# An edge-convolution kernel: picking, summing and ReLU matmuls regrouped, and 24 picked steps in place of 26

### What is the reference?

```python
xn = (x - mean) * rsqrt(var + 1e-5) * gamma + beta       # over the nodes
xi, xj = xn[dst], xn[src]
h = relu(concatenate([xi, xj - xi], -1) @ W1 + b1)       # 128 hidden
msg = h @ W2 + b2                                        # 64 channels
agg = segment_max(msg, dst, num_segments=N)              # empty ones: 0
out = layernorm(x + relu(agg))                           # over channels
```

### Which lines change?

The number of picked steps goes from 26 to 24. A picked tile takes the high and middle pieces as one 128-column matmul for each stream, and the low piece as one 64-column matmul for each stream that is added to the high piece's rows; the two halves of a stream's result go on as 128 rows into the hidden layer, where the weight is there twice. All tiles of a step now stand in one batch at the step's end. The matmul of sums takes both streams at once: 106 stationary columns and 129 moving ones (two streams' rows and one column of ones) in place of 42 and 65, and the parts that mix streams are not used. ReLU takes both streams in one instruction. Waits that others cover are left out, the order of the steps on the engines is shifted, and the last two windows are normed as one group in place of two.

```diff
-    AHEAD = 5
-    PICKED = 26
+    AHEAD = 6
+    PICKED = 24
...
-    GROUPS = [(w, w + WB) for w in range(0, LB, WB)] + [(LB, NW - 2), (NW - 2, NW - 1), (NW - 1, NW)]
+    GROUPS = [(w, w + WB) for w in range(0, LB, WB)] + [(LB, NW - 2), (NW - 2, NW)]
...
+                pool.wait_ge(y_ready, len(GROUPS))
                 for p in range(WB - 2, WB):
-                    pool.wait_ge(y_ready, LB // WB + p - WB + 4)
                     scatter(p)
...
+                def take_picked(k):
+                    act.wait_ge(segment_ps, picked.index(k) + 1)
+                    act.activation(xp, ps_g[:, :, :], ACT.Copy).then_inc(x_sb, 1)
...
-                    for h in range(2):
-                        act.activation(hid[:, k % 2, h, :], ps_h[:, h, :], ACT.Relu, bias=bias1[:, :]).then_inc(hid_sb, 1)
+                    act.activation(hid[:, k % 2, :, :], ps_h[:, :, :], ACT.Relu, bias=bias1[:, :]).then_inc(hid_sb, 1)
...
-                    for w in range(NPC):
-                        for h in range(2):
-                            last = pe.matmul(ps_g[h * C:(h + 1) * C, :], xtab[0:PN, w, t, :], oh[0:PN, n % NOH, h * GE:(h + 1) * GE],
-                                             start=(t == 0 and w == 0), stop=(t == TN - 1 and w == NPC - 1))
+                    for h in range(2):
+                        last = pe.matmul(ps_g[:, h, :], xtab[0:PN, t, 0:2, :].rearrange("p w c -> p (w c)"),
+                                         oh[0:PN, n % NOH, h * GE:(h + 1) * GE], start=t == 0, stop=t == TN - 1)
...
+                def narrow(n):
+                    for h in range(2):
+                        pe.matmul(ps_g[h * C:(h + 1) * C, h, :], xtab[0:PN, n % TN, 2, :],
+                                  oh[0:PN, n % NOH, h * GE:(h + 1) * GE], start=False, stop=False)
+
+                def select(n, upto):
+                    if n < upto and n % TN == 0:
+                        parts = (wide, narrow)
+                    else:
+                        parts = (narrow, wide)
+                    for m in range(n, upto):
...
+                        pe.wait_ge(oh_ready, m + 1)
+                        parts[0](m)
+                    for m in range(n, upto):
+                        parts[1](m)
...
                 def hidden_src(k):
-                    pe.wait_ge(x_sb, k + 1)
                     for h in range(2):
-                        last = pe.matmul(ps_h[:, h, :], w_xs[h * C:(h + 1) * C, :], xg[h * C:(h + 1) * C, k % 2, :],
-                                         start=False, stop=True)
+                        if k in picked:
+                            last = pe.matmul(ps_h[:, h, :], w_xs[:, :], xp[:, h, :], start=False, stop=True)
+                        else:
+                            last = pe.matmul(ps_h[:, h, :], w_xs[h * C:(h + 1) * C, :], xg[h * C:(h + 1) * C, k % 2, :],
+                                             start=False, stop=True)
                     last.then_inc(hid_ps, 1)
...
                     for t in range(TG):
-                        for h in range(2):
-                            last = pe.matmul(ps_acc[h * 64:h * 64 + SL, p * C1:(p + 1) * C1], pick[:, j % 2, t * 2 + h, :],
-                                             rows[:, j % 2, t * 2 + h, :], start=(i == 0 and t == 0),
-                                             stop=(i == WI - 1 and t == TG - 1))
+                        last = pe.matmul(ps_acc[0:ROWS, q * NR:(q + 1) * NR], pick_cols[:, j % 2, t, 0:ROWS], rows[:, j % 2, t, :],
+                                         start=(i == 0 and t == 0), stop=(i == WI - 1 and t == TG - 1))
```

More of the change, by code:

```diff
@@ L61, in edge_conv_program @@
     GT = -(-E // P)
-    ND = 8
+    ND = 6
+    NR = 2 * C + 1
+    CUTS = (0, 3, 5, WB)
     assert C == 64 and HID == P and S <= E < 2 * S and TILES == NB * SB and 0 < LR < TN and PN * TN <= N + SL and TN == 2 * TH - 1 and NW <= P
@@ L67, in edge_conv_program @@
     total = PICKED * TN
-    picked, fill, tiles, taken_at = [], [], 0, []
+    picked, fill, tiles = [], [], 0
     for k in range(NI):
@@ L72, in edge_conv_program @@
         want = total * max(k - 1, 0) // (NI - REST) - tiles
[L73 to L80, removed]
-    gathered = [k for k in range(NI) if k not in picked]
+        fill.append(max(0, min(want, 8, (len(picked) + 1) * TN - tiles, total - tiles)))
+        tiles += fill[k]
+    ahead = [min(total, max(sum(fill[0:k + 1]) + AHEAD, min(k + 1, 2) * NOH // 2)) for k in range(NI + 1)]
+    gathered = [k for k in range(NI) if k not in picked]
+    sub_of, sub_ends = {}, {}
+    for w in range(NW):
+        a = max(c for c in CUTS if c <= w % WB)
+        sub_of[w] = w % WB - a
+        if w % WB + 1 in CUTS:
+            sub_ends[w * WI + WI + 2] = (a, w % WB + 1)
     ends = {w1 * WI + 2: (n, w0 % WB, w0 % WB + w1 - w0) for n, (w0, w1) in enumerate(GROUPS)}
-    lone = [ends.pop(NI)[0:2], ends.pop(NI + 2)[0:2]]
     LAST = NI - 3
     first_step = [0] + [k + 1 for k in picked]
-    assert len(picked) == PICKED and tiles == total and picked[-1] < LAST and GROUPS[-3][1] * WI + 2 == NI - 2
+    assert len(picked) == PICKED and tiles == total and picked[-1] < LAST and GROUPS[-2][1] * WI + 2 == NI - 2
+    assert all(ahead[k] - NOH <= sum(fill[0:k]) for k in range(NI + 1)) and all(fill[k] == 0 for k in range(2))
     def sides(k):
@@ L166, in edge_conv_program @@
         runmax = sb("runmax", [P, 2, GE])
-        rows = sb("rows", [P, 2, TG * 2, C1])
+        rows = sb("rows", [P, 2, TG, NR])
         xwin = sb("xwin", [ROWS, WB, C])
@@ L224, in edge_conv_program @@
         ps_xt = [ps_x, ps_k]
-        ps_a = [ps_x, ps_m, ps_k, ps_r]
+        ps_a = [ps_x, ps_mr, ps_k, ps_g[:, 1, :]]
         ps_order = ps_acc[0:1, 0:1]
         node_keys_ps = ps_k[0:PN, :].bitcast(bf16)
[L228 to L232, removed]
+        ps_sum = ps_g[:, 0, 0:1]
+        ps_var = ps_g[:, 0, 1:2]
+        ps_bias = ps_g[:, 0, 2:3]
+        ps_slot = ps_mr[0:SR, 0:1]
+        ps_tail = ps_mr[0:ROWS, 0:WB + 1]
+        last_keys_ps = ps_acc[:, 0:TG * NW]
         ps_src = [ps_h[:, 0, :], ps_h[:, 1, :]]
@@ L351, in load_resets @@
                 s = w % NS
-                for h in range(2):
-                    sp.dma_start(rb[h * C:(h + 1) * C, s, :],
-                                 reset_dram[w:w + 1, h * WE:(h + 1) * WE].to_broadcast([C, WE])).then_inc(rst_in[s], 16)
+                pair = bass.AP(tensor=reset_dram.tensor, offset=w * 2 * WE, ap=[[WE, 2], [0, C], [1, WE]])
+                sp.dma_start(rb[:, s, :], pair).then_inc(rst_in[s], 16)
             table = a_dram[0:PN * TN, :, :].rearrange("(p t) w c -> p t (w c)", t=TN)
@@ L429, in _ @@
                         load_nodes(w // WB)
+                    if w >= WB and w % WB == 2:
                         store_nodes(w // WB - 1)
@@ L620, in norm_std, with take_x @@
                 def norm_std(n, c0, c1):
-                    act.wait_ge(end_step, n * ND + 7)
+                    act.wait_ge(end_step, n * ND + 5)
                     act.activation(norm[:, 3, c0:c1], norm[:, 2, c0:c1], ACT.Sqrt, bias=eps_col[0:ROWS, :], scale=1.0 / C).then_inc(end_std, 1)
[L624 to L632, removed]
+                def take_x(k):
+                    act.wait_ge(x_ps, gathered.index(k) + 1)
+                    act.activation(xg[:, k % 2, :], ps_x[:, :], ACT.Copy).then_inc(x_sb, 1)
@@ L654, in _ @@
                     if k + 1 in picked:
-                        act.wait_ge(segment_ps, picked.index(k + 1) + 1)
-                        act.wait_ge(hid_ps, k)
-                        act.activation(xg[:, (k + 1) % 2, :], ps_g[:, :], ACT.Copy).then_inc(x_sb, 1)
+                        take_picked(k + 1)
                     if 1 <= k <= 2:
@@ L666, in _ @@
                         last_piece(2 * k, *LAST_GROUPS[2 * k])
-                    window_onehot(k + 1)
+                    if k == 0:
+                        window_onehot(1)
+                    if k + 2 < NI:
+                        window_onehot(k + 2)
                     for g in range(2 * k, min(2 * k + 2, XG)):
@@ L683, in _ @@
                 hidden(NI - 1)
-                lone_square(0, lone[0][1])
                 take_rows(NI - 1)
-                lone_square(1, lone[1][1])
+                norm_square(*ends[NI + 2])
+                norm_std(*ends[NI + 2])
             with act.Else():
@@ L733, in _ @@
                 dve.tensor_copy(src_ix[:, 0, q0:q1, :], first_ix[:, q0:q1, :]).then_inc(src_ix_ready, 1)
-            dve.memset(rows[:, :, :, C:C1], 1.0).then_inc(ones_ready, 1)
+            dve.memset(rows[:, :, :, 2 * C:NR], 1.0).then_inc(ones_ready, 1)
             dve.memset(eps_col[:, :], EPS).then_inc(ones_ready, 1)
@@ L873, in node_onehot, with add_bias @@
                         take_nodes(n // TN)
[L874 to L879, removed]
-                    dve.tensor_scalar(oh[0:PN, n % NOH, :], node_keys_ps, n % TN + 0.5, None, ALU.is_equal).then_inc(oh_ready, 1)
```

(152 more changed lines are left out.)

75 lines of the change are left out of this document (28 added, 47 removed).

### What does the profiler show before the change?

One profiled execution on the slowest core, in us unless ns is written; L12 is line 12 of the kernel. 1 busy time (PEld: TensorE's weight loads), 2 busy tenths in 40 slices (PEclk: granted clock), 3 DMA queues, 4 the chain that ended last, 5 costly groups with the idle time before them and its releaser, 6 DMA issues.

```text
span 1736.4 us, 37345 instructions
## 1 busy us (share of the span) xinstructions
PE 1638.2 (94%) x14371; PEld 841.5 (48%) x14371; DVE 1221.1 (70%) x1958; ACT 958.4 (55%) x1313; POOL 1302.1 (75%) x1372
## 2 busy tenths in 40 slices
PE   4599999999999999999999999999999999999985
PEld 3254455454455545454554545554455544455442
DVE  5687776766776868777677777777687777777743
ACT  4565555555564565556556555655555565565553
POOL 7777777777777777777777777777777777777775
PEclk7699999999999999999999999999999999999996
DMA  7733324333342342343333333423524324324221
GB/s 177 218 90 92 85 53 118 89 83 98 80 97 73 83 120 66 78 105 82 89 99 82 90 78 84 116 70 77 125 68 104 79 71 100 98 53 118 66 73 14
DMA packets 134613, 158.04 MB, mean 91 GB/s; under 512 B 77736, under 2 KB 79717, under 8 KB 134404
## 3 DMA queue, kind: packets, MB, share of 16 engines
q1 hardware_dynamic: 89190, 110.79, 21.4%
q0 software_dynamic: 43952, 44.66, 14.2%
q10 hardware_dynamic: 1294, 0.20, 0.1%
HBM read 147.77 MB, written 9.39 MB: 91 GB/s over the span
## 4 chain that ended last, share of the span: by engine, by line
PE 84%; DVE 6%; ACT 4%; issue 3%; POOL 2%; DMA 1%; ACTq 1%; POOLq 0%; SPq 0%; DVEq 0%
PE ps_g L1113 44%; PE ps_h L1172 11%; PE ps_m L1149 9%; PE ps_r L1157 6%; PE ps_h L1167 5%; PE ps_acc L1186 4%; PE ps_x L1139 4%; POOL xs L470 2%; DVE oh L880 2%; ACT hid L650 1%; DVE runmax L952 1%; ACT best L591 1%; ACT best L595 1%; DMA kb<-keys_dram 0%; DVE step_t L893 0%
## 5 line engine op out<-in xcount | busy, mean ns | idle before, releaser
L470 POOL DMA_INDIRECT xs<-in_x,src_ix x1356 | 1289.3, 951 | 415.4 <-issue 410.6
L1113 PE MATMUL ps_g<-oh,xtab 128*64 128x512 bf16 x7644 | 917.0, 380 | 0.0
L880 DVE TENSOR_SCALAR oh<-ps_k 128x1024 bf16<-128x1024 bf16 x1274 | 794.2, 681 | 117.2 <-PE ps_m L1149 116.4
L1113 PEld LDWEIGHTS ps_g<-oh,xtab 128*64 128x64 bf16 x7644 | 413.0, 110 | 514.6 <-issue 127.2
L636 ACT ACTIVATE rows<-ps_r 128x512 f32<-128x512 f32 x196 | 116.8, 596 | 542.9 <-PE ps_r L1157 527.5
L650 ACT ACTIVATE hid<-ps_h,bias 128x512 f32<-128x512 f32 x392 | 248.2, 684 | 173.5 <-PE ps_h L1172 171.8
L972 DVE TENSOR_TENSOR best<-ps_acc,last_key 128x336 f32<-128x336 f32 x196 | 99.1, 505 | 293.8 <-PE ps_m L1149 292.4
L952 DVE TENSOR_TENSOR_SCAN runmax<-rb,runmax,ps_m 128x512 f32<-128x512 bf16 x196 | 249.4, 1272 | 8.5 <-PE ps_m L1149 8.5
L591 ACT ACTIVATE best<-kb,minus_key 126x1024 bf16<-126x1024 bf16 x196 | 224.6, 1146 | 7.4 <-DMA kb<-keys_dram 7.4
L595 ACT ACTIVATE best<-best,ones 126x1024 bf16<-126x1024 bf16 x196 | 225.1, 1148 | 6.4
L1149 PE MATMUL ps_m<-hid,w 128*64 128x512 f32 x784 | 204.6, 600 | 23.4 <-DVE runmax L952 14.0
(11 more groups left out here) (168 smaller groups left out, 360.2 us busy)
## 6 DMA issues: line engine op xcount, KB each, us to landing
kb<-keys_dram SPq DMA_DIRECT2D x98, 504.0 KB
rb<-reset_dram SPq DMA_DIRECT2D x196, 128.0 KB
xs<-in_x,src_ix POOLq DMA_INDIRECT x1356
src_t<-in_src SPq DMA_DIRECT2D x52, 256.0 KB
aw<-a_dram SPq DMA_DIRECT2D x196, 31.5 KB
a_dram<-oh SPq DMA_DIRECT2D x6, 672.0 KB, 3.7
xwin<-xp_dram SPq DMA_DIRECT2D x196, 10.5 KB
out<-y SPq DMA_DIRECT2D x182, 10.5 KB
```

What stands on the lines that cost most here:

```text
L470: pool.indirect_dma_start(xs[:, u, t, h, :], None, x[:, :], bass.IndirectOffsetOnAxis(ap=src_ix[:, b, q + t, h:h + 1], axis=0))\
L880: dve.tensor_scalar(oh[0:PN, n % NOH, :], node_keys_ps, n % TN + 0.5, None, ALU.is_equal).then_inc(oh_ready, 1)
L1113: last = pe.matmul(ps_g[h * C:(h + 1) * C, :], xtab[0:PN, w, t, :], oh[0:PN, n % NOH, h * GE:(h + 1) * GE], start=(t == 0 and w == 0), sto ...
```

### How fast was the old version?

| | before |
|---|---|
| time, median of 3 runs | 1735.33 us (1735.32 to 1736.52) |
| the profiled execution | 1738.22 us, span 1736.4 us |
| TensorE busy | 1638.2 us, 94% |
| GpSimd busy | 1302.1 us, 75% |
| VectorE busy | 1221.1 us, 70% |
| ScalarE busy | 958.4 us, 55% |
| mean granted TensorE clock | 0.975 |

### What was predicted before the run?

It took TensorE and GpSimd to bound the kernel together, with GpSimd's gathers as the floor and TensorE landing near that pace: 1735.3 + 20.1 (16 gathers) + 2 (one more scatter) = 1757 us, range 1750 to 1774.

### What happened to the run time?

Slower: a run takes 3.9% more time than it did.

The changed kernel takes 1803.71 us (median of 8 runs, 1802.77 to 1805.41) where the kernel before takes 1736.48 us (median of 8, 1735.32 to 1739.59): 1.0386 times as long, 95% interval 1.0375 to 1.0397, so 67 us slower.

A forecast was written before the change was run, and what follows sets the result against it.

The forecast's parts named there:

- GpSimd as the floor: GpSimd's gathers: 16 more at 1.256 us each add 20.1 us, a floor that no saving on TensorE lowers.
- one scatter more at the end: Program end: two scatters instead of one follow, as the last two windows are normed together; about 2 us more.
- The sums: TensorE's matmuls of sums: eight unpaired cost 0.3 to 0.4 us a step more than sixteen, about 70 us over 196 steps.
- The picks: TensorE's picking matmuls: still three passes, 0.70 us a tile; two picked steps fewer save 98 x 0.70 = 69 us.
- The source half of the hidden layer in a picked step: TensorE, second layer input of a picked step: loses its pairing, up to 0.9 us x 24 = 20 us.
- The way to a faster kernel: GpSimd's issues: 0.02 us off each of 1372 would save 27 us, giving 1730 us; chance of faster 0.07.

### Why was the prediction wrong?

The direction was right, the size was not: 1757 us with a range of 1750 to 1774 us was forecast, 1803.7 us was measured.

**The main cause of the slowdown is the matmul of sums.** Sixteen fp32 matmul instructions a step, of 42 stationary and 65 moving columns, placed in two halves of the array's columns, held TensorE for 0.45 us. Eight of 106 and 129 columns held it for 1.06 us, 0.13 us each. With the old sums put back into a kernel that was otherwise changed but kept 26 picked steps, the time fell from 1867.8 to 1738.0 us, that is 130 us (1867.8 us is a single run). The change buys back 64 us by picking two steps fewer (1867.8 against 1803.7 us), and pays 15.6 us at the start.

**GpSimd as the floor: right as a mechanism, but not what ended the kernel.** The prediction said that 16 more gathers at 1.256 us each lift a floor by 20 us. They do: with the old sums the kernel takes 1760.0 us with 24 picked steps and 1738.0 us with 26, 22 us apart, and with 24 TensorE waits 62.6 us for gathered rows. The 1760.0 us are what the forecast of 1757 us describes. The 2 us that it added for one scatter more at the end have the right size (the last two start 1.87 us apart). But in the changed kernel TensorE is 44 us above that floor.

**The sums: the term that failed.** The prediction gave the eight 0.3 to 0.4 us a step more than the sixteen, about 70 us, and let it cancel against the 69 us of two picked steps; from that it followed that TensorE lands near GpSimd's new pace and may add a few microseconds. Measured are 130 us, 0.66 us a step. The prediction shows no working for its 0.3 to 0.4 us, but what it adds them to can be checked. It took 0.62 us as the price of the sixteen. That is the length of their row in the timeline, which ends after the next batch has begun; from start to start they held TensorE for 0.45 us. So it put the eight at 0.92 to 1.02 us, not far below the 1.06 us measured, and the sixteen 0.17 us too high, which is 33 us in 196 steps. Nor does the price follow the moving columns: halving them to 65 gave back only 31 us, and an instruction took 0.11 us even so. Whether the load of the 106 stationary columns sets that price stays open.

**The picks: right.** Two wide matmuls and a narrow pair were said to take as long as three narrow pairs, 0.70 us a tile; six tiles take 4.02 us, 0.67 us each. Two picked steps fewer were to save 69 us and saved 64.

**The source half of the hidden layer in a picked step: right.** The prediction called it the second layer input; up to 0.9 us a picked step was forecast for its lost pairing, 20 us in all. In the changed trace such a batch of four lasts from 799.30 to 801.11 us, 1.81 us, and that of a gathered step from 809.90 to 810.96 us, 1.06 us: 0.75 us, 18 us in 24 steps.

**The start: missed.** The reset rows of a window (they restart the running maximum at each node) came by two DMAs and now come by one, whose source has an outermost dimension of 2. In the crowded first 100 us this backs up SyncE's queue: the issue of the next segment's source rows takes 6.5 us in place of 1.06, ScalarE waits 13.1 us for them, and TensorE 14.7 us for ScalarE. Putting back the two DMAs alone brought 15.6 us. It counts because TensorE hardly waits after that; in a kernel that GpSimd holds, the same edit changed nothing (1738.0 and 1737.2 us).

**The account.** The runs lead from one kernel to the other step by step. With sums, picks and reset loads as before, the rest of the change (wide picking, ReLU in one, fewer waits, the new order) takes 1737.2 us against 1736.5, no difference (ratio 1.0002, 0.9992 to 1.0013). The single reset load makes that 1738.0 us, the eight sums 1867.8 us, and 24 picked steps 1803.7 us: +0.7 +0.9 +129.8 -64.1 is 67 us. In this order the stop at the start costs next to nothing, because TensorE had room for it: without the stop it waited 10.6 us for gathered rows, with it for none. In the changed kernel there is no such room and the stop costs its 15.6 us. Then 130 - 64 + 16 is 82 us, and the 15 us above the measured 67 are, by subtraction, what the rest of the change saves on TensorE; no run measures them alone.

**The way to a faster kernel** that the prediction named, shorter issues on GpSimd, did not come: the median gather takes 944 ns before and after.

### What carries over to other kernels?

Fewer matmul instructions are not less time: look at whether the old ones ran in pairs, take both prices start to start in the timeline (not the length of a row, nor the mean of one), and price the new one by the nearest unpaired row of the same type with its stationary width, not by its moving columns alone. The trace before had such rows: two batches of four fp32 transposes of 128 stationary and 128 moving columns hold TensorE for 0.49 and 0.44 us (807.13 to 807.62 to 808.06 us), 0.12 and 0.11 us each. Eight at that price are an estimated 0.88 to 0.98 us, 0.43 to 0.53 us more than the sixteen and 84 to 104 us in 196 steps, which is nearer to the measured 130 us than the 70 us that were forecast.

Where two engines are tied, a change that relieves one and loads the other must be summed for each, and the larger sum is the time; two estimates of 70 us that cancel are not a small number but a large uncertainty.

A DMA that is merged for the sake of fewer issues should keep a long outermost dimension on both sides, above all where others queue behind it: here a source with an outermost dimension of 2 cost 15.6 us.

### What did the runs show of the hardware?

- Eight fp32 matmul instructions of 106 stationary and 129 moving columns took 1.06 us, 0.13 us each; with 65 moving columns 0.89 us, 0.11 us each; sixteen of 42 stationary and 65 moving columns, in two column halves, 0.45 us, 0.03 us each.
- Picking in bf16 gained nothing from four instructions in place of six: a tile took 0.67 us in the changed kernel and 0.65 us before (eighteen instructions from 810.77 to 812.71 us). With 512 moving columns each, an instruction of 64 stationary columns in a column half took 0.11 us there, and one of 128 took 0.22 us (fourteen from 812.24 to 815.27 us in the kernel with the old sums and 26 picked steps).
- One DMA of 256 KB whose source is two rows, each repeated 64 times, ended with 30 packets fewer than two DMAs of 128 KB, and cost 15.6 us once, at the start; in the steady run, where it is loaded windows ahead, it cost nothing that shows (15.4 us apart at the fifth scan and at the 195th).
